# Attention and feed-forward kernel: SyncE issues other DMAs between a stack's stores and the loads that read them back, and the residual's load and store get steps of their own

## The chip, the cores and the metric

The kernel runs on one core of a Trainium2 chip. The metric is the device time of one execution in microseconds (us). Engines are named as in the profile: PE is TensorE, PEld its weight loads, DVE is VectorE, ACT is ScalarE, POOL is GpSimd, SP is SyncE, and SPq is a DMA that SP issues.

## The reference

The input `x` has 8 batches of 128 tokens with 512 features, and each batch has a context of the same shape. What is computed, cut to what matters:

```
q, k, v = layernorm(x) @ Wq.T + bq,  ctx @ Wk.T + bk,  ctx @ Wv.T + bv      # 16 heads, 8 wide, 4 components m
q, k, v = each + 0.1 * amp * einsum('bhsdi,hij->bhsdj', each, interference)
scores  = einsum('bhqdm,bhkdm->bhqkm', q, k) / sqrt(8)
out     = softmax(scores over k) applied to v, per head and component
x1      = x + out @ Wo.T + bo
y       = x1 + W_down( silu(layernorm(x1) @ W_gate.T) * (layernorm(x1) @ W_up.T) )   # inner size 1376
```

## The kernel before

Attention goes batch by batch. Each of the 8 batches has 8 steps on every engine; a step handles two heads (a pair). At step `g` PE computes the scores of pair `g` (line 820), DVE takes their row maxima (`mx`, L643), and PE computes the scores a second time for pair `g - 5`, transposed and with the maximum subtracted (L831), ACT takes the exponential (`PT`, L499), and PE multiplies with the values (L850). The second scores get the maximum through two rows of `Qst` that POOL fills by DMA (L454).

The scores read two "stacks" for each batch, `Kst` and `Qst`: the projected keys or queries (`kq`), transposed, split into a high and a low part (`kqH` on ACT, `kqL` on DVE) and laid out anew. The new layout is made through DRAM: SP stores three parts of 256 KB to `stack_scratch` (L359), waits until they have landed (L361), and reads four pieces of 192 KB back into the stack (L368). There are three buffers of each stack.

All other work of a batch is a list of jobs, placed on steps by `plan()`. `OPERANDS` gives steps counted from eight steps before a batch's first one (for example the norm, the transposes `xT`, the projections `proj`, the stacks `stack`); `SECOND` is the same for batch 1. `RESULTS` gives steps counted from a batch's first one: `norm_out` divides by the softmax sums, `resid` adds the output bias to the residual `xres` (DVE L732), `oT` transposes the attention's output (PE L918), `out` is its projection (PE L775) and its addition to `xres` (DVE L736), `stats2`, `norm2` and `x2T` are the second layer norm. `WITHIN` orders the jobs of one step. Every engine walks the same steps and takes, of each job, its own part, in that order; an engine waits in its own queue, so whatever stands behind a waiting instruction waits as well.

SP has no computation; it walks the same list and only waits and issues DMAs. In a batch's eight steps (numbered here by the step modulo 8) it does, before the change:

- step 0, job `out`: wait for L736, store `xres` to DRAM (L378).
- step 2, job `xT`: wait for the transposes on PE, load the next `xin` (L348).
- step 3, job `stack` of K: wait for `kqL`, three stores, wait for them to land, four loads; then job `x2T`: wait for `oTL`, two stores of 256 KB (L382).
- step 4, job `norm_out`, first half: load `x[b]` into `xres` (L375).
- step 5, job `stack` of Q, of the batch after: as for K.
- step 7, job `split_ctx`: load the next context `cin` (L345).

DVE's use of `xres` is the job `resid` on step 6 (L732): it waits for the load of step 4. Behind it on DVE stand the second half of `norm_out` (step 6) and the maxima of step 7.

After the attention the feed-forward part runs on PE from 359 us on (L775 for gate and up, L938 for down), with 22 blocks of 128 inner features, for two halves of the tokens.

Of the kernel before, what the change touches and what calls it, by code (L numbers as in the profile page):

```python
# [27 lines left out]
RING = 3  # L28
PTN = 4
TOK = 512  # L30
KW, QW, VW = range(3)
# [6 lines left out]
def region_last(r):  # L38
# [3 lines left out]

OPERANDS = dict(norm=-8, xn=-7, xT=-6, proj_q=-4, stack_q=-3, split_ctx=-1, proj_k=2, stack_k=3, proj_v=6)

SECOND = dict(norm=-2, xn=-1, xT=0, proj_q=1, stack_q=2)

RESULTS = dict(shift=(2, 4, 6, 8), norm_out_0=12, norm_out_1=14, resid=14, oT=15, out=16, stats2=17, norm2=18,
               x2T=19)  # L50

WITHIN = ("shift", "norm", "xn", "resid", "stats2", "norm2", "split_ctx", "stack", "norm_out", "proj", "xT", "oT",
          "out", "x2T")

PREPARE = dict(weights_v=-4, proj_v=-3, bias_v=-4, split_wo=-4, biasT=-4, bias_out=-1)

# [15 lines left out]
def plan():  # L72

    at = {}

    def place(step, *job):
        at.setdefault(max(step, FIRST), []).append(job)

    W = lambda w: [("W", w, k) for k in range(KB)]
    for job in (*W(KW), ("norm", 0), ("split_ctx", 0), ("bias", KW), ("xn", 0), ("proj", KW, 0), *W(QW), ("stack", KW, 0),  # L80
                ("xT", 0), ("bias", QW), ("proj", QW, 0), *W(VW)[:2], ("stack", QW, 0)):
        place(FIRST, *job)
    for job in W(VW)[2:]:
        place(PREPARE["weights_v"], *job)
    place(PREPARE["proj_v"], "proj", VW, 0)
    place(PREPARE["bias_v"], "bias", VW)
    place(PREPARE["split_wo"], "Wo")
    place(PREPARE["biasT"], "biasT")
    place(PREPARE["bias_out"], "bias_out")
    for b in range(B):  # L90
        t = PAIRS * b
        for u in range(GROUPS):
            place(t + RESULTS["shift"][u], "shift", b, u)
    for b in range(B):
        t = PAIRS * (b - 1)
        if b:
            early = OPERANDS if b > 1 else SECOND
            place(t + early["norm"], "norm", b)
            place(t + early["xn"], "xn", b)
            place(t + early["xT"], "xT", b)  # L100
            place(t + early["proj_q"], "proj", QW, b)
            place(t + early["stack_q"], "stack", QW, b)
            place(t + OPERANDS["split_ctx"], "split_ctx", b)
            place(t + OPERANDS["proj_k"], "proj", KW, b)
            place(t + OPERANDS["stack_k"], "stack", KW, b)
            place(t + OPERANDS["proj_v"], "proj", VW, b)
        t += PAIRS
        place(t + RESULTS["norm_out_0"], "norm_out", b, 0)
        place(t + RESULTS["norm_out_1"], "norm_out", b, 1)
        place(t + RESULTS["oT"], "oT", b)  # L110
        place(t + RESULTS["out"], "out", b)
        place(t + RESULTS["resid"], "resid", b)
        place(t + RESULTS["stats2"], "stats2", b)
        place(t + RESULTS["norm2"], "norm2", b)
        place(t + RESULTS["x2T"], "x2T", b)
    for j in range(EARLY):
        place(WEIGHTS["load"], "ffw_load", j)
        place(WEIGHTS["split"][j], "ffw", j)
    t = PAIRS * B
    place(t + BLOCKS["x2"], "x2_load", 0)  # L120
    place(t + BLOCKS["load"], "ffw_load", EARLY)
    for n in range(LEAD):
        place(t + BLOCKS["gate"][n], "gate", n)
        place(t + BLOCKS["up"][n], "up", n)
    place(t + BLOCKS["split"], "ffw", EARLY)
    for g, jobs in at.items():
        if g >= 0:
            jobs.sort(key=lambda j: WITHIN.index(j[0]) if j[0] in WITHIN else len(WITHIN))
    return range(FIRST, max(at) + 1), at


def build(nc, x, ctxT, Wq, Wk, Wv, WoT, bq, bk, bv, bo, mix, amp, WgT, WuT, WdT, out):
    steps, at = plan()
    NO_BANK = ("split_ctx", "norm", "xn", "resid", "stats2", "norm2", "Wo", "ffw", "ffw_load", "x2_load", "gate", "up")
    order = [j for g in steps for j in at.get(g, []) if j[0] not in NO_BANK]
    JOB = {j: n for n, j in enumerate(order)}

# [11 lines left out]
    with ExitStack() as ctx:  # L149
        sem = lambda n: ctx.enter_context(nc.semaphore(n))  # L150
        scr = nc.dram_tensor("stack_scratch", [2, 2, M, PARTS, DK, H, S], F32, kind="Internal").ap()
# [17 lines left out]
        Kst, Qst = [], []  # L169
# [18 lines left out]
        stats2 = sb("stats2", [P, 6])  # L188
# [10 lines left out]
        bias = [sb(f"bias{w}", [P, D]) for w in range(2)]  # L199
# [3 lines left out]
        xres = sb("xres", [P, D])  # L203
# [52 lines left out]
        stack_in = [[sem(f"stack_in{w}{i}") for i in range(RING)] for w in range(2)]  # L256
# [9 lines left out]
        nm_ready, rec_ready, on_ready, resid = sem("nm_ready"), sem("rec_ready"), sem("on_ready"), sem("resid")  # L266
# [15 lines left out]
        def since(eng, s, n):  # L282

            if n > 0:
                eng.wait_ge(s, n)

        def ended(eng, *j):

            if j[0] == "norm_out":
                eng.wait_ge(on_ready, 3 * j[1] + 1 + 2 * j[2])  # L290
            elif j in DONE:
                eng.wait_ge(dve_done, DONE[j])
            else:
                eng.wait_ge(act_done, ACTED[j])

        def multiplied(eng, *j):

            eng.wait_ge(job_ready, JOB[j] + 1)
# [9 lines left out]
        def _(sp):  # L308
# [30 lines left out]
            for g in steps:  # L339
                for j in at.get(g, []):  # L340
                    b = j[-1]
                    if j[0] == "split_ctx" and b + 1 < B:

                        sp.wait_ge(low_ctx, b + 1)
                        sp.dma_start(cin[:, :, :], ctxT[b + 1].rearrange("(k p) t -> p k t", p=P)).then_inc(c_in, 16)  # L345
                    if j[0] == "xT" and b + 1 < B:
                        multiplied(sp, *j)
                        sp.dma_start(xin[:, :], x[b + 1]).then_inc(x_in, 16)  # L348
                    if j[0] == "stack":
                        w = j[1]  # L350
                        ended(sp, *j)
                        r = b % RING
                        st = (Kst, Qst)[w][r]
                        own = scr[w, b % 2]
                        if b >= 2:

                            sp.wait_ge(stack_in[w][(b - 2) % RING], 16 * M * ((b - 2) // RING + 1))
                        for part, src in enumerate(((kqH, kqL, kqH), (kqH, kqH, kqL))[w]):
                            sp.dma_start(own[:, part].rearrange("m d h t -> (d h) m t"),  # L359
                                         src[w][:, :, :].bitcast(F32)).then_inc(stack_written[w], 16)  # L360
                        sp.wait_ge(stack_written[w], 16 * PARTS * (b + 1))  # L361
                        if b < RING:
                            sp.wait_ge(ones_set, min(b, 1) + (b == 2) + 1)
                        else:

                            sp.wait_ge(b_ready, PAIRS * (b - RING + 1))
                        for m in range(M):
                            sp.dma_start(st[SLOT * m:SLOT * m + RROWS, :, :].rearrange("p h t -> p (h t)").bitcast(F32),  # L368
                                         own[m].rearrange("s d h t -> (s d) (h t)")).then_inc(stack_in[w][r], 16)
                    if j[0] == "norm_out" and j[2] == 0:  # L370
                        b = j[1]

                        since(sp, x2n_ready, b)
                        since(sp, x1_written, 16 * b)
                        sp.dma_start(xres[:, :], x[b]).then_inc(xres_in, 16)  # L375
                    if j[0] == "out":
                        ended(sp, *j)
                        sp.dma_start(x1d[b], xres[:, :]).then_inc(x1_written, 16)  # L378
                    if j[0] == "x2T":
                        ended(sp, *j)  # L380
                        for p, src in enumerate((oTH, oTL)):
                            sp.dma_start(x2d[p, :, :, b * S:b * S + S], src[:, :, :].bitcast(F32)  # L382
                                         ).then_inc(x2_written, 16)
                    if j[0] == "ffw_load":
                        if b == 0:

                            ended(sp, "proj", VW, B - 1)
                        load_weights(b)
                    if j[0] == "x2_load":

                        sp.wait_ge(b_ready, PAIRS * (B - 1))
                        sp.wait_ge(x2_written, 32 * 4)
                        load_x2(0)
# [598 lines left out]
```

## Time and profile before

| what | value |
|---|---|
| device time, three runs | 538.8, 540.15 (median), 541.67 us |
| the profiled execution's own time | 535.39 us |
| its span, first to last instruction | 533.6 us |
| mean granted TensorE clock | 0.914 of full speed |
| PE busy | 458.9 us, 86% of the span |
| DVE busy | 268.8 us, 50% |
| ACT busy | 173.0 us, 32% |
| attention: from the start to the last `x2T` | 359 us |
| feed-forward part | 174.6 us |

The span is counted from the first instruction to the last; the device time also holds what lies around them (1.8 us in the profiled execution). A row of the trace in order of time has its start, its length, the engine, the line and the operation, the tiles written and read, how many instructions are merged in it, and in brackets how long the engine sat idle before it and what ended that. A granted clock of 1.00 is 2.4 GHz, one of 0.50 is 1.2 GHz.

### The profile page before, as it was taken

Reading aid. Unit: us, or ns where it says so; the run is one execution under the profiler, and the core shown is the slowest. Engines: PE = TensorE matmul, PEld = TensorE weight load, DVE = VectorE, ACT = ScalarE, POOL = GpSimd, SP = SyncE. Lnnn points to the kernel's source line nnn. Section 1 sums busy time; section 2 is a strip of 40 time slices with the busy share of each in tenths; the row PEclk is TensorE's granted clock in tenths of the full one; section 3 lists DMA queues with packets and bytes.
Section 4 is the critical chain, followed back from the end, with each engine's and each line's share of the span. In section 5 each row is a group of like instructions: output and inputs, shape, how many; then the busy total and the mean of one; then the engine's idle time right before and its main releaser. Section 6 shows DMA issues by size and latency. Waiting matters only on the chain.

```text
span 533.6 us, 9086 instructions
## 1 busy us (share of the span) xinstructions
PE 458.9 (86%) x3596; PEld 353.3 (66%) x3596; DVE 268.8 (50%) x523; ACT 173.0 (32%) x373; POOL 55.8 (10%) x98
## 2 busy tenths in 40 slices
PE   4784886998789897797887788769999999999997
PEld 4672664666566675575665566548888878888885
DVE  3664564668567673665563781352345324222223
ACT  3340143444435444244343563222243211111110
POOL 6001111122020220120210111000000000000000
PEclk9997796999989989689897659978999999999999
DMA  8463276473745727426351762209325004000002
GB/s 239 176 177 99 61 192 149 114 184 95 192 102 149 188 82 194 112 61 182 82 137 46 210 211 81 60 20 314 120 78 163 2 0 157 2 0 1 1 1 79
DMA packets 68394, 60.20 MB, mean 113 GB/s; under 512 B 7200, under 2 KB 56352, under 8 KB 66816
## 3 DMA queue, kind: packets, MB, share of 16 engines
q1 hardware_dynamic: 66304, 59.08, 39.6%
q0 software_dynamic: 2048, 0.54, 0.5%
q8 instruction: 29, 0.48, 0.4%
q14 instruction: 13, 0.11, 0.1%
HBM read 38.09 MB, written 20.97 MB: 111 GB/s over the span
## 4 chain that ended last, share of the span: by engine, by line
PE 58%; DMA 17%; issue 9%; DVE 8%; SPq 5%; ACT 2%; POOL 0%; POOLq 0%; ACTq 0%; DVEq 0%
PE PS L775 32%; PE PS L938 12%; DMA xres<-in_x_dram 6%; PE PS L820 5%; DMA stack_scratch<-kqH 5%; PE PS L850 4%; DVE mx L643 3%; SPq L368 2%; DMA Qst<-nmT 1%; DMA stack_scratch<-kqL 1%; SPq L359 1%; SPq L382 1%; DMA Kst<-stack_scratch 1%; PE PS L870 1%; DMA Qst<-stack_scratch 1%
## 5 line engine op out<-in xcount | busy, mean ns | idle before, releaser
L499 ACT ACTIVATE PT<-PS 128x512 f32<-128x512 f32 x128 | 69.4, 594 | 99.5 <-PE PS L831 99.4
L643 DVE TENSOR_REDUCE mx<-PS 128x4 f32<-128x512 f32 x128 | 82.1, 683 | 15.5 <-PE PS L820 14.7
L820 PE MATMUL PS<-Kst,Qst 24*128 24x128 f32 x512 | 62.3, 324 | 31.1 <-DVE mx L643 18.2
L820 PEld LDWEIGHTS PS<-Kst,Qst 24*128 24x128 f32 x512 | 43.2, 207 | 58.8 <-DVE mx L643 21.7
L831 PE MATMUL PS<-Qst,Kst 26*128 26x128 f32 x512 | 61.8, 322 | 1.5 <-ACT PT L499 1.2
L454 POOL DMA_DIRECT2D Qst<-nmT x64 | 36.6, 576 | 194.6 <-ACT nmT L463 194.6
L626 DVE SCALAR_TENSOR_TENSOR hu<-th,PS 128x512 f32<-128x512 f32 (+1 forms) x22 | 15.1, 687 | 69.7 <-ACT th L484 69.7
L831 PEld LDWEIGHTS PS<-Qst,Kst 26*128 26x128 f32 x512 | 42.6, 205 | 3.8 <-issue 1.4
L850 PE MATMUL PS<-PT,Vpad 128*32 128x128 f32 x1024 | 43.7, 314 | 0.0
L484 ACT ACTIVATE th<-PS 128x512 f32<-128x512 f32 (+1 forms) x22 | 13.1, 597 | 74.6 <-PE PS L775 74.6
L938 PE MATMUL PS<-dH,hH 128*128 128x512 f32 (+1 forms) x88 | 35.1, 399 | 1.7 <-DVE oTL L602 1.7
L775 PE MATMUL PS<-x2H,uH 128*128 128x512 f32 (+1 forms) x88 | 35.2, 400 | 0.0
L938 PE MATMUL PS<-dL,hH 128*128 128x512 f32 (+1 forms) x88 | 35.0, 398 | 0.0
L471 ACT ACTIVATE hH<-hf 128x512 fp32r<-128x512 f32 (+1 forms) x22 | 13.9, 632 | 65.0 <-DVE hf L631 65.0
L775 PE MATMUL PS<-x2L,uH 128*128 128x512 f32 (+1 forms) x88 | 34.9, 397 | 0.0
L938 PE MATMUL PS<-dH,hL 128*128 128x512 f32 (+1 forms) x88 | 34.8, 395 | 0.0
L775 PE MATMUL PS<-x2H,uL 128*128 128x512 f32 (+1 forms) x88 | 34.8, 395 | 0.0
L775 PE MATMUL PS<-x2H,gH 128*128 128x512 f32 (+1 forms) x88 | 34.5, 392 | 0.0
L775 PE MATMUL PS<-x2L,gH 128*128 128x512 f32 (+1 forms) x88 | 34.3, 390 | 0.0
L775 PE MATMUL PS<-x2H,gL 128*128 128x512 f32 (+1 forms) x88 | 34.3, 390 | 0.0
L775 PE MATMUL PS<-WH,cH 128*128 128x512 f32 x64 | 28.8, 449 | 5.2 <-ACT nmT L463 2.9
L850 PEld LDWEIGHTS PS<-PT,Vpad 128*32 128x32 f32 x1024 | 29.9, 124 | 4.4 <-ACT PT L499 0.3
(106 smaller groups left out, 776.9 us busy)
## 6 DMA issues: line engine op xcount, KB each, us to landing
stack_scratch<-kqH SPq DMA_DIRECT2D x32, 256.0 KB, 4.3
Kst<-stack_scratch SPq DMA_DIRECT2D x32, 192.0 KB
Qst<-stack_scratch SPq DMA_DIRECT2D x32, 192.0 KB
stack_scratch<-kqL SPq DMA_DIRECT2D x16, 256.0 KB, 4.1
fin<-in_WgT_dram SPq DMA_DIRECT2D x10, 256.0 KB, 3.2
fin<-in_WuT_dram SPq DMA_DIRECT2D x10, 256.0 KB, 3.6
fin<-in_WdT_dram SPq DMA_DIRECT2D x10, 256.0 KB, 3.7
xin<-in_x_dram SPq DMA_DIRECT2D x8, 256.0 KB, 2.8
```

The source lines that it names most:

```text
L368: sp.dma_start(st[SLOT * m:SLOT * m + RROWS, :, :].rearrange("p h t -> p (h t)").bitcast(F32), own[m].rearrange("s d h t -> (s d) (h t)")) ...
L454: pool.dma_start(Qst[j[1] % RING][RROWS + p:P:SLOT, 4 * u:4 * u + 4, :].bitcast(F32), nmT[q % 2][4 * M * p:4 * M * (p + 1), :].bitcast(F32 ...
L471: act.activation(hH[n % 2][0:mj, :], hf[0:mj, :], ACT.Copy).then_inc(hH_ready, 1)
L484: act.activation(th[0:mj, :], PS[0:mj, n % 2, :], ACT.Tanh, scale=0.5).then_inc(th_ready, 1)
L499: act.activation(PT[e % PTN][:, k, :, :], PS[:, 2 + k, :].rearrange("p (c t) -> p c t", c=4), ACT.Exp, scale=DK ** -0.5).then_inc(exp_read ...
L626: dve.scalar_tensor_tensor(out=hu[0:mj, :], in0=th[0:mj, :], scalar=1.0, in1=PS[0:mj, n % 2, :], op0=ALU.add, op1=ALU.mult).then_inc(hu_re ...
L643: dve.tensor_reduce(mx[:, 2 * k:2 * k + 2, 2 * i:2 * i + 2], PS[:, k, :].rearrange("p (m h t) -> p m h t", m=2, h=2), AX.X, ALU.max, negat ...
L775: last = pe.matmul(out_, lhs(l, i), rhs(r, i), start=(k == 0), stop=(k == 3 * n - 1))
L820: last = pe.matmul(PS[:, bank, (2 * half + h) * S:(2 * half + h + 1) * S], Q[r0:r0 + RROWS, 2 * i + h, :], K[r0:r0 + RROWS, 2 * i + h, :], ...
L831: last = pe.matmul(PS[:, 2 + bank, (2 * (1 - half) + h) * S:(2 * (1 - half) + h + 1) * S], K[r0:r0 + SROWS, 2 * k + h, :], Q[r0:r0 + SROWS ...
L850: last = pe.matmul(PS[32 * m:32 * m + 32, 4 + rg % 2, 0:S], Vpad[b % 2][:, h, m, :], PT[v % PTN][:, m // 2, 2 * (m % 2) + h % 2, :], start ...
L938: last = pe.matmul(PS[:, 4 + t, :], a[n % 2][0:mj, t * S:t * S + S], c[j][0:mj, :], start=(j == 0 and k == 0), stop=(j == FB - 1 and k == 2))
```

## The change

A stack's job on SP is divided into `stack` (the three stores) and a new job `stack_load` (wait for their landing, four loads), which is placed one step later for K and two steps later for Q (one step for batch 1's Q). The load of `xres` leaves `norm_out` (step 12 of a batch) for a job `xres` on step 11; the store of `xres` leaves `out` (step 16) for a job `x1` on step 17. In `WITHIN` the three new jobs stand ahead of `stack`, and so ahead of `xT` and `x2T`. None of them has a part on an engine other than SP.

```diff
-OPERANDS = dict(norm=-8, xn=-7, xT=-6, proj_q=-4, stack_q=-3, split_ctx=-1, proj_k=2, stack_k=3, proj_v=6)
+OPERANDS = dict(norm=-8, xn=-7, xT=-6, proj_q=-4, stack_q=-3, load_q=-1, split_ctx=-1, proj_k=2, stack_k=3, load_k=4, proj_v=6)
-SECOND = dict(norm=-2, xn=-1, xT=0, proj_q=1, stack_q=2)
+SECOND = dict(norm=-2, xn=-1, xT=0, proj_q=1, stack_q=2, load_q=3)
-RESULTS = dict(shift=(2, 4, 6, 8), norm_out_0=12, norm_out_1=14, resid=14, oT=15, out=16, stats2=17, norm2=18,
+RESULTS = dict(shift=(2, 4, 6, 8), norm_out_0=12, norm_out_1=14, xres=11, resid=14, oT=15, out=16, x1=17, stats2=17, norm2=18,
-WITHIN = ("shift", "norm", "xn", "resid", "stats2", "norm2", "split_ctx", "stack", "norm_out", "proj", "xT", "oT",
-          "out", "x2T")
+WITHIN = ("shift", "norm", "xn", "resid", "stats2", "norm2", "split_ctx", "stack_load", "xres", "x1", "stack",
+          "norm_out", "proj", "xT", "oT", "out", "x2T")
...
@@ SP's queue
                         for part, src in enumerate(((kqH, kqL, kqH), (kqH, kqH, kqL))[w]):
                             sp.dma_start(own[:, part].rearrange("m d h t -> (d h) m t"),
                                          src[w][:, :, :].bitcast(F32)).then_inc(stack_written[w], 16)
+                    if j[0] == "stack_load":
+                        w = j[1]
+                        r = b % RING
+                        st = (Kst, Qst)[w][r]
                         sp.wait_ge(stack_written[w], 16 * PARTS * (b + 1))
...
-                    if j[0] == "norm_out" and j[2] == 0:
-                        b = j[1]
+                    if j[0] == "xres":
 
                         since(sp, x2n_ready, b)
                         since(sp, x1_written, 16 * b)
                         sp.dma_start(xres[:, :], x[b]).then_inc(xres_in, 16)
-                    if j[0] == "out":
-                        ended(sp, *j)
+                    if j[0] == "x1":
+                        ended(sp, "out", b)
                         sp.dma_start(x1d[b], xres[:, :]).then_inc(x1_written, 16)
```

## Rows read from the trace of the kernel before

**Rows 1.** The page: busy time by engine, and the chain that ended last, by line.

```profile
PE 458.9 (86%) x3596; PEld 353.3 (66%) x3596; DVE 268.8 (50%) x523; ACT 173.0 (32%) x373; POOL 55.8 (10%) x98
PE PS L775 32%; PE PS L938 12%; DMA xres<-in_x_dram 6%; PE PS L820 5%; DMA stack_scratch<-kqH 5%; PE PS L850 4%; DVE mx L643 3%; SPq L368 2%; DMA Qst<-nmT 1%; DMA stack_scratch<-kqL 1%; SPq L359 1%; SPq L382 1%; DMA Kst<-stack_scratch 1%; PE PS L870 1%; DMA Qst<-stack_scratch 1%
```

**Rows 2.** The waits: who waited for whom, us in total, times, longest.

```profile
DVE xres L732 <- DMA xres<-in_x_dram: 26.9, 6, 7.1
PE PS L918 <- DVE on L723: 12.5, 6, 3.6
```

**Rows 3.** SP's queue in order of time, 164 to 176 us, then two DVE rows.

```profile
164.39 0.37 SPq L359 DMA_DIRECT2D stack_scratch<-kqH  x1
...
165.46 0.54 SPq L359 DMA_DIRECT2D stack_scratch<-kqH  x1
168.60 1.55 SPq L368 DMA_DIRECT2D Kst<-stack_scratch  x4
170.19 0.52 SPq L382 DMA_DIRECT2D x_scratch<-oTH  x1
...
171.49 0.62 SPq L375 DMA_DIRECT2D xres<-in_x_dram  x1
...
158.40 0.62 DVE L743 TENSOR_SCALAR on<-xres,mv,rstd 128x512 f32<-128x512 f32 x1
177.00 0.69 DVE L732 TENSOR_TENSOR xres<-xres,bob 128x512 f32<-128x512 f32 x1 [3.17 <-DMA xres<-in_x_dram]
```

**Rows 4.** DMA issues: size of one, median us from issue to landing.

```profile
xin<-in_x_dram SPq DMA_DIRECT2D x8, 256.0 KB, 2.8
xres<-in_x_dram SPq DMA_DIRECT2D x8, 256.0 KB, 6.1
```

**Rows 5.** PE in order of time: waits of the batch at 145, 214 and 345 us.

```profile
145.58 0.63 PE L918 MATMUL PS<-ident,on 128*128 128x128 f32 x4 [1.43 <-DVE on L723]
146.89 0.33 PE L820 MATMUL PS<-Kst,Qst 24*128 24x128 f32 x2 [0.68 <-DVE mx L643]
214.48 1.09 PE L918 MATMUL PS<-ident,on 128*128 128x128 f32 x4 [3.03 <-DVE on L723]
215.79 0.47 PE L820 MATMUL PS<-Kst,Qst 24*128 24x128 f32 x2 [0.22 <-DVE mx L643]
345.55 0.72 PE L918 MATMUL PS<-ident,on 128*128 128x128 f32 x4 [3.59 <-DVE on L723]
```

**Rows 6.** Stretches: length, busy us of engines, granted clock, DMA share, GB/s.

```profile
119.00:153.30 34.30, 29.43 (x339) 21.54 (x342) 22.36 (x48) 14.60 (x35) 5.67 (x10) 0.95 0.58 147
153.30:184.90 31.60, 27.75 (x340) 20.29 (x342) 22.36 (x48) 14.35 (x35) 5.67 (x10) 1.00 0.52 142
184.90:223.80 38.90, 32.89 (x338) 23.98 (x342) 22.45 (x48) 14.59 (x35) 5.67 (x10) 0.82 0.52 133
223.80:259.60 35.80, 30.77 (x342) 22.49 (x342) 21.35 (x46) 14.84 (x35) 5.11 (x9) 0.90 0.46 121
259.60:293.60 34.00, 27.52 (x322) 19.90 (x320) 18.62 (x41) 12.89 (x32) 5.12 (x9) 0.85 0.30 80
```

**Rows 7.** The same for a stretch of low clock, and the feed-forward part.

```profile
149.20:151.20 2.00, 2.00 (x8) 1.61 (x7) 1.18 (x4) 0.55 (x2) 1.06 (x2) 0.50 0.88 190
359.00:533.60 174.60, 170.97 (x744) 139.58 (x744) 58.84 (x89) 35.33 (x61) 0.00 (x0) 0.99 0.22 70
```

**Rows 8.** Batch 1's K stack: SP's queue and the PE row that waited for it.

```profile
67.82 0.36 SPq L348 DMA_DIRECT2D xin<-in_x_dram  x1
68.23 0.43 SPq L359 DMA_DIRECT2D stack_scratch<-kqH  x1
...
76.04 1.53 SPq L368 DMA_DIRECT2D Kst<-stack_scratch  x4
82.89 0.33 PE L820 MATMUL PS<-Kst,Qst 24*128 24x128 f32 x2 [3.85 <-DMA Kst<-stack_scratch]
```

**Rows 9.** PE at 180 us: the first scores of a batch.

```profile
180.03 0.33 PE L820 MATMUL PS<-Kst,Qst 24*128 24x128 f32 x2 [0.68 <-DVE mx L643]
```

More of the change, by code:

```diff
@@ L79, in plan @@
     W = lambda w: [("W", w, k) for k in range(KB)]
-    for job in (*W(KW), ("norm", 0), ("split_ctx", 0), ("bias", KW), ("xn", 0), ("proj", KW, 0), *W(QW), ("stack", KW, 0),
-                ("xT", 0), ("bias", QW), ("proj", QW, 0), *W(VW)[:2], ("stack", QW, 0)):
+    for job in (*W(KW), ("norm", 0), ("split_ctx", 0), ("bias", KW), ("xn", 0), ("proj", KW, 0), *W(QW), ("stack", KW, 0), ("stack_load", KW, 0),
+                ("xT", 0), ("bias", QW), ("proj", QW, 0), *W(VW)[:2], ("stack", QW, 0),
+                ("stack_load", QW, 0)):
         place(FIRST, *job)
@@ L102, in plan @@
             place(t + early["stack_q"], "stack", QW, b)
+            place(t + early["load_q"], "stack_load", QW, b)
             place(t + OPERANDS["split_ctx"], "split_ctx", b)
@@ L105, in plan @@
             place(t + OPERANDS["stack_k"], "stack", KW, b)
+            place(t + OPERANDS["load_k"], "stack_load", KW, b)
             place(t + OPERANDS["proj_v"], "proj", VW, b)
@@ L109, in plan @@
         place(t + RESULTS["norm_out_1"], "norm_out", b, 1)
+        place(t + RESULTS["xres"], "xres", b)
+        place(t + RESULTS["x1"], "x1", b)
         place(t + RESULTS["oT"], "oT", b)
@@ L133, in build @@
     steps, at = plan()
-    NO_BANK = ("split_ctx", "norm", "xn", "resid", "stats2", "norm2", "Wo", "ffw", "ffw_load", "x2_load", "gate", "up")
+    NO_BANK = ("split_ctx", "norm", "xn", "resid", "stats2", "norm2", "Wo", "ffw", "ffw_load", "x2_load", "gate", "up",
+               "stack_load", "xres", "x1")
     order = [j for g in steps for j in at.get(g, []) if j[0] not in NO_BANK]
@@ L351, in _ @@
                         ended(sp, *j)
-                        r = b % RING
-                        st = (Kst, Qst)[w][r]
                         own = scr[w, b % 2]
@@ L368, in _ @@
                             sp.dma_start(st[SLOT * m:SLOT * m + RROWS, :, :].rearrange("p h t -> p (h t)").bitcast(F32),
-                                         own[m].rearrange("s d h t -> (s d) (h t)")).then_inc(stack_in[w][r], 16)
-                    if j[0] == "norm_out" and j[2] == 0:
-                        b = j[1]
+                                         scr[w, b % 2, m].rearrange("s d h t -> (s d) (h t)")
+                                         ).then_inc(stack_in[w][r], 16)
+                    if j[0] == "xres":
                         since(sp, x2n_ready, b)
```

## The prediction

> **What bounds the kernel now.** I began with busy times and the chain [rows 1]. PE is busy for 458.9 of 533.6 us, so a change of DMA order can only give back PE's idle time and time at a low clock. The chain holds a transfer that has no place in a PE-bound kernel: 6% of it (32 us) is the load of `xres`. The second view is the waits: DVE's L732 waited for that load 6 times, 26.9 us in all [rows 2]. The third is SP's queue, which says why it was late: SP has the K stack's stores, 2.6 us of waiting for them, four loads and the two `x2T` stores ahead of it, so a load that needs only `norm2` of the batch before (on DVE at 158.40) is issued at 171.49 [rows 3]. It then lands in 6.1 us, where the same 256 KB into `xin`, issued on a quieter queue, take 2.8 us [rows 4].
>
> A stall of DVE isn't yet time on the path, since PE has a value projection and a step's scores queued meanwhile. PE's rows give the part that comes through: it waits for `on` (the `norm_out` queued behind L732) ahead of L918, then for the maxima ahead of L820 [rows 5].
>
> The feed-forward part has PE busy for 170.97 of 174.60 us at clock 0.99 [rows 7]; no part of the change is in it, and I count nothing for it.
>
> **The change part by part.**
>
> 1. *Load of `xres` ahead of the K stack's stores (step 3, was 4).* SP reaches it behind the `xin` load of step 2. It needs `norm2`, done at 159.0, and the K stores were issued from 164.39 on, so it goes out in between, 0.6 us of issue in a queue that is idle there [rows 3]. It lands 3 to 6 us later [rows 4], by 170. L732 started at 177.00 after 3.17 us of idling, so it could start at 173.8. The wait goes in all six batches. What PE gets back: the waits for `on` are 12.5 us in 6 [rows 2], of which 3.59 belongs to the last batch, after the attention's scores, where L732 doesn't wait [rows 5]; that leaves 8.9. The waits of L820 right behind these are 0.68 and 0.22 in the two batches shown [rows 5]; the six are three of 0.68 and three of 0.22 or 0.23, 2.7 us. Sum 11.6 us. What is late next, once L732 doesn't wait: `oTL`, since ACT copies `cH` before `oTH` at that place; I take 0.2 us for each of 6 batches off. Left: 10.4 us.
>
> 2. *The clock.* It is lower where PE idles. From length and mean granted clock, time at 1.2 GHz in a stretch is 2 x (1 - clock) x length: 3.4, 0, 14.0, 7.2 and 10.2 us in the five batches [rows 6]. The batch with the shortest PE wait behind the stall (1.09 us) is the one at full clock; the longest (3.25 us) has 14.0 us of low clock, which shows in the row itself, as L918 takes 1.09 us there against 0.63 [rows 5], and a stretch just after the stall at 145 us has clock 0.50 [rows 7]. Half speed costs PE at most half of this time: 34.8 / 2 = 17.4 us. Bounds: 0 (it all stays, at other places) and 17.4. PE has other waits in each batch which may start such stretches too, and not all of the time at 1.2 GHz lies behind a stall; I take the middle, 8.7 us. The five stretches check it: the one with full clock and a 1.09 us wait is 31.60 us [rows 6], so 30.5 without. Four at 30.5 against 140.6 now is 18.6, and the fifth, which has fewer projections, 34.0 - 2.65 - 2.5 = 28.8, gives 5.2. That is 23.8 as the most that these stretches would give with nearly all the clock back; my terms 1 and 2 make 19.1.
>
> 3. *K: four loads a step later, the two `x2T` stores ahead of them.* Cover: the stack is needed at the batch's first scores, 180.03 now [rows 9] and about 178.9 with the 1.1 us of this batch gone. How long the loads take, this stretch doesn't show; the nearest row is batch 1's: issued at 76.04, PE released at 82.89, 6.85 us [rows 8]. From 168.60 that gives 175.5. The x2T stores ahead (512 KB, at the 190 GB/s of a busy stretch [rows 7], 2.8 us) make it 178.3 if they are wholly in front, 175.5 if they fit in while SP waits for the landing. Slack is 0.6 to 3.4 us: hidden, cost 0. Bounds 0 and what a late stack costs (below).
> The row for the load of `xres` behind such traffic is 6.1 us against 2.8 [rows 4]; the same delay can now meet the K loads. The Trainium skill (DMA: Bandwidth & Descriptors, section on queues, rings and completion order) says that on each DMA engine the descriptors of one issuing queue are consumed in ring order; by that the x2T stores are wholly in front of the K loads, which is the 178.3 us of the sum above and speaks against this part of the change, and the trace's 6.1 us agrees with it.
>
> 4. *Q: stores on step 5, loads on step 7 behind `cin`.* These loads serve the batch after next: a batch and more of slack. SP no longer waits there with nothing to issue; what that frees, `cin` and the `xres` store, wasn't waited for. Cost 0; from below and above 0.5 us, since the DMAs share the engines.
>
> 5. *Store of `xres` a step later.* Read back only in the feed-forward part, and the next load of `xres`, which must wait for it, is two steps later. Cost 0.
>
> 6. *Start.* For batch 1 PE waits 3.85 us for K [rows 8]. The `xin` load that stood between Q's loads and K's stores (0.36 us) is now issued while SP waited, so K's stores go out 0.4 us sooner: gain 0.4, bounds 0 and 1 (less traffic in front). In the first list of jobs nothing changes its place.
>
> Instructions added or removed: none, on any engine.
>
> Sum: 10.4 + 8.7 + 0.4 = 19.5 us. From the profiled execution's own 535.4 that makes 515.9. The three timed runs lie higher, with a median of 540.15; I take the difference of 4.7 as the clock's luck in that execution and subtract from the median: 520.7 us.
>
> **The rivals.**
>
> A. *The waits go, the clock doesn't come back.* Gain 10.4 + 0.4, perhaps less 1 to 3 when the low clock falls on denser work: about 530. For it: the batch before the longest stall has time at 1.2 GHz without an idle time as long. Against: the batch at full clock ran its whole 31.6 us on the same mix of work [rows 6].
>
> B. *All of the clock comes back as well*: at most 10.4 + 17.4 + 0.4 = 28.2, so 512, and by the check on the stretches 23.8 + 0.4, so 516. Against: PE's other waits per batch stay, and the fourth batch has 7.2 us of low clock behind only 2.3 us of wait.
>
> C. *The K stack comes late; this ends slower.* K's loads stand behind `x2T`, and PE stops at L820 on each batch's first step. Slack is 0.6 to 3.4 us. Each us beyond it costs six or seven times, and the idle PE loses clock as it does behind L732 now, so about 1.7 us for each (8.7 of clock on 11.6 of idle in terms 1 and 2). The gain of 19.5 is used up when the loads land 19.5 / (6.5 x 1.7) = 1.8 us after their slack, at about 181; at 1 us beyond that the time is 540 + 11 = 551. For it: batch 1's K stack is late today, and its stores took 7 us to land behind other loads [rows 8]. Against: that needed 768 KB in front, here it is 512 KB of which most moves while SP waits.
>
> D. *It doesn't do what it says.* The load of `xres` stays late, as `norm2`, or SP's wait for it, comes later than the stack's stores: 540. Against: 158.40 and 164.39 in [rows 3] are 5 us apart, and no wait ahead of it in SP's queue is for something later.
>
> **How the numbers follow.** The forecast (waits gone, about half the clock back) 0.60; A 0.25; B 0.05; C 0.05; D 0.05. The time is that of the likeliest, 520.7, called 521. The range holds the forecast, A with part of its gain lost to new waits (533), and reaches to B (511). Half a per cent, 2.7 us, is about what a measurement of this kernel can tell from no change. Faster by more: 0.60 + 0.25 + 0.05 = 0.90. Within: D, 0.05. Slower: C, 0.05.
>
> **What would show it.** Right, if L732's wait for the load is gone from the waits (under 2 us), L918's wait for `on` falls to the last batch's 3.6 us, the load of `xres` is issued ahead of K's stores and lands in about 3 us, the attention ends near 340 and not 359 us, and the batches' stretches are 30 to 32 us at a clock over 0.93. Step 3 is wrong if PE waits for `Kst` at more than batch 1. Term 2 is wrong if the batches' clocks stay near 0.85 with the waits gone; that would be rival A. The whole is wrong if the stretches stay near 34 us with L732 no longer waiting: then something else was late just behind it.

## The result and the profile after the change

The changed kernel took 516.9 us (median of four runs, 514.8 to 522.0), beside 540.9 us for the kernel before (four runs, 538.8 to 546.5): ratio 0.9555, 95% interval 0.9453 to 0.9656. Timed again with the first experiments, the same kernel stood at 0.9658 (0.9590 to 0.9727) against a kernel before of 538.3 us. Both intervals hold 0.96, a gain of about 21 us; the forecast was 521 us. The profiled execution of after took 517.5 us, that of before 535.4.

Page of after, busy time by engine and the chain that ended last, by line. The kernel's lines have moved by eight on these engines: L740 is resid, L926 the transposes `oT`, L828 the first scores, L783 the projections.

```profile
PE 453.8 (88%) x3596; PEld 349.8 (68%) x3596; DVE 268.8 (52%) x523; ACT 172.1 (33%) x373; POOL 55.7 (11%) x98
PE PS L783 38%; PE PS L946 12%; PE PS L828 7%; PE PS L858 5%; DVE mx L651 3%; DMA stack_scratch<-kqL 2%; PE PS L839 1%; DMA Qst<-nmT 1%; DMA stack_scratch<-kqH 1%; DMA Kst<-stack_scratch 1%; DMA Qst<-stack_scratch 1%; PE PS L878 1%; DVE kqL L610 1%; ACT PT L507 1%; PE PS L926 1%
```

The load of `xres`, 6% of the chain in [rows 1], isn't in the chain any more, and the PE lines have taken its share. PE's busy time is 5 us shorter with the same instructions, and the mean granted clock is 0.924 against 0.914.

Waits of after: who waited for whom, us in total, times, longest.

```profile
PE PS L828 <- DVE mx L651: 14.2, 16, 1.3
PE PS L926 <- DVE on L731: 3.6, 1, 3.6
PE PS L828 <- DMA Kst<-stack_scratch: 3.2, 1, 3.2
```

Against [rows 2], L740 has no row for the `xres` load, and L926 waits once, in the last batch, where it did before. The wait of L828 for the maxima fell from 18.2 to 14.2 us.

SP's queue of after, 159 to 169 us, in order of time, then the DVE row of resid in that batch.

```profile
159.33 0.36 SPq L354 DMA_DIRECT2D xin<-in_x_dram  x1
159.79 0.38 SPq L383 DMA_DIRECT2D xres<-in_x_dram  x1
162.99 0.38 SPq L363 DMA_DIRECT2D stack_scratch<-kqH  x1
...
164.92 0.56 SPq L390 DMA_DIRECT2D x_scratch<-oTH  x1
165.52 0.72 SPq L390 DMA_DIRECT2D x_scratch<-oTL  x1
167.26 1.70 SPq L376 DMA_DIRECT2D Kst<-stack_scratch  x4
...
172.32 0.68 DVE L740 TENSOR_TENSOR xres<-xres,bob 128x512 f32<-128x512 f32 x1
```

The order is the one that was expected: `xres` goes out 3 us ahead of the K stores, where in [rows 3] it came 7 us after the first of them, and resid starts with no wait.

DMA issues of after: size, and median us to landing. It was 6.1 us for `xres` in [rows 4].

```profile
xres<-in_x_dram SPq DMA_DIRECT2D x8, 256.0 KB, 3.0
```

The stretches of the five batches of after: length, busy us of the engines, clock, DMA share, GB/s, to be laid beside [rows 6]; the last row is the feed-forward part, beside [rows 7].

```profile
118.40:149.00 30.60, 27.69 (x339) 20.27 (x342) 22.46 (x48) 14.24 (x35) 5.66 (x10) 1.00 0.60 158
149.00:182.50 33.50, 30.59 (x342) 22.46 (x342) 22.38 (x49) 14.48 (x35) 5.67 (x10) 0.90 0.55 145
182.50:214.60 32.10, 29.18 (x338) 21.34 (x340) 22.36 (x48) 14.49 (x35) 5.67 (x10) 0.95 0.57 151
214.60:245.20 30.60, 27.69 (x339) 20.28 (x342) 21.52 (x45) 14.24 (x35) 5.11 (x9) 1.00 0.60 154
245.20:275.00 29.80, 26.16 (x318) 19.06 (x322) 18.49 (x40) 12.64 (x32) 5.12 (x9) 0.89 0.35 92
340.90:515.70 174.80, 171.50 (x744) 139.90 (x744) 58.83 (x89) 35.33 (x61) 0.00 (x0) 0.99 0.22 70
```

The five stretches together are 156.6 us against 174.6, 18 us less, which is the whole difference of the two spans (533.6 and 515.7). The feed-forward part is 174.8 against 174.6 us. Not every batch gained: the second stretch was 31.6 us at full clock before and is 33.5 us at 0.90 after.

The profiled executions of e4_xres_late (731 us, PE at 1.2 GHz nearly throughout) and of e9_overlap_k1 (1389 us) were disturbed, so no row of theirs is used, and every ratio below is formed from the undisturbed executions of both kernels alone, so that it isn't the quotient of the two medians.

### The profile page after: what moved, and what is told of

It is laid out like the page before. It is cut to its first block, busy times and chain, and to the rows that moved or that the text cites. A ratio compares the mean times of both kernels' runs of the same rounds, so it can differ in the third digit from the quotient of the medians.

```text
span 515.7 us, 9086 instructions
## 1 busy us (share of the span) xinstructions
PE 453.8 (88%) x3596; PEld 349.8 (68%) x3596; DVE 268.8 (52%) x523; ACT 172.1 (33%) x373; POOL 55.7 (11%) x98
## 4 chain that ended last, share of the span: by engine, by line
PE 68%; issue 9%; DMA 9%; DVE 8%; ACT 3%; SPq 2%; POOL 0%; POOLq 0%; ACTq 0%; DVEq 0%
PE PS L783 38%; PE PS L946 12%; PE PS L828 7%; PE PS L858 5%; DVE mx L651 3%; DMA stack_scratch<-kqL 2%; PE PS L839 1%; DMA Qst<-nmT 1%; DMA stack_scratch<-kqH 1%; DMA Kst<-stack_scratch 1%; DMA Qst<-stack_scratch 1%; PE PS L878 1%; DVE kqL L610 1%; ACT PT L507 1%; PE PS L926 1%
## 5 line engine op out<-in xcount | busy, mean ns | idle before, releaser
L828 PE MATMUL PS<-Kst,Qst 24*128 24x128 f32 x512 | 61.8, 322 | 27.3 <-DVE mx L651 14.2
L828 PEld LDWEIGHTS PS<-Kst,Qst 24*128 24x128 f32 x512 | 42.8, 205 | 54.4 <-DVE mx L651 20.2
L858 PE MATMUL PS<-PT,Vpad 128*32 128x128 f32 x1024 | 42.5, 308 | 0.0
L783 PE MATMUL PS<-x2H,uH 128*128 128x512 f32 (+1 forms) x88 | 35.1, 399 | 0.0
L783 PE MATMUL PS<-x2L,uH 128*128 128x512 f32 (+1 forms) x88 | 35.0, 398 | 0.0
L783 PE MATMUL PS<-x2H,uL 128*128 128x512 f32 (+1 forms) x88 | 34.8, 396 | 0.0
L783 PE MATMUL PS<-x2H,gH 128*128 128x512 f32 (+1 forms) x88 | 34.5, 392 | 0.0
L783 PE MATMUL PS<-x2H,gL 128*128 128x512 f32 (+1 forms) x88 | 34.3, 390 | 0.0
L783 PE MATMUL PS<-x2L,gH 128*128 128x512 f32 (+1 forms) x88 | 34.3, 390 | 0.0
L783 PE MATMUL PS<-WH,cH 128*128 128x512 f32 x64 | 29.4, 460 | 4.9 <-ACT nmT L471 2.5
L639 DVE SCALAR_TENSOR_TENSOR hf<-hu,PS 128x512 f32<-128x512 f32 (+1 forms) x22 | 15.1, 688 | 33.2 <-PE PS L783 30.8
```

The source lines that it names most:

```text
L639: dve.scalar_tensor_tensor(out=hf[0:mj, :], in0=hu[0:mj, :], scalar=0.5, in1=PS[0:mj, 2 + n % 2, :], op0=ALU.mult, op1=ALU.mult).then_inc( ...
L783: last = pe.matmul(out_, lhs(l, i), rhs(r, i), start=(k == 0), stop=(k == 3 * n - 1))
L828: last = pe.matmul(PS[:, bank, (2 * half + h) * S:(2 * half + h + 1) * S], Q[r0:r0 + RROWS, 2 * i + h, :], K[r0:r0 + RROWS, 2 * i + h, :], ...
L858: last = pe.matmul(PS[32 * m:32 * m + 32, 4 + rg % 2, 0:S], Vpad[b % 2][:, h, m, :], PT[v % PTN][:, m // 2, 2 * (m % 2) + h % 2, :], start ...
```

## The experiments

Theory 1: the load of `xres` came late; it held DVE at resid, and behind resid stood `norm_out` and the maxima that PE needed; nothing else of the change matters. Its rivals: dividing the stacks' stores and loads frees SP and is part of the gain; the store of `xres` has a part; the time is a matter of DMA traffic. Ratios are to the kernel before on the same chip (medians 538.3, 538.0 and 539.1 us in the three groups of runs).

**The changed kernel again.**

> The changed kernel once more, as the measure for the others of this chip. Both theories: 515 to 519 us, 0.955 of before. Only the profiled executions are 18 us apart while the medians are 24 us apart; if the profiled execution of before was a lucky one, the ratio here stays near 0.955, if the medians were an accident of few runs it comes nearer to 0.966.

Measured: 518.84 us, ratio 0.9658 (0.9590 to 0.9727). The first comparison's 24 us were partly the spread of four runs; over both, the gain is 18 to 24 us, and the 17.9 us between the two profiled executions are no outlier.

**Only the moves of `xres`.** Edit of the changed kernel:

```diff
-            place(t + early["load_q"], "stack_load", QW, b)
-            place(t + OPERANDS["load_k"], "stack_load", KW, b)
...
-                    if j[0] == "stack_load":
-                        w = j[1]
+                    if j[0] == "stack":
                         r = b % RING
```

> The load and the store of xres have their new steps, but each stack's loads follow its stores directly, as before. Theory 1 (only the late load of xres cost time, by holding DVE at resid): the whole gain is here, 515 to 520 us, and L732 has no wait for the load. Theory 2 (the division of stores and loads frees SP, and that is a good part of the gain): at most half of the gain, 528 us or more.

Measured: 517.82 us, ratio 0.9668 (0.9612 to 0.9723); the changed kernel beside it had 0.9658. The whole gain is here, and the division of stores and loads, which is most of the diff, adds nothing that can be measured. The waits of this kernel have no row for L736 and the load. A stretch of it:

```profile
117.30:147.90 30.60, 27.68 (x338) 20.26 (x342) 22.45 (x48) 14.24 (x35) 5.67 (x10) 1.00 0.54 150
```

That is the 30.6 us of the changed kernel's full-clock batches; four batches in a row had this length.

**Only the load of `xres`.** As the last, with `x1=16` for `x1=17`.

> As the one with only xres moved, but the store of xres stays on step 16: only its load has a step of its own. Theory 1: the store has no part in the gain, 515 to 520 us. Theory 2 (SP standing in the wait for the out addition held up the xin load or the stacks): 522 us or more.

Measured: 518.72 us, ratio 0.9658 (0.9595 to 0.9721). The store's place doesn't matter.

**Only the division.** Edit of the changed kernel:

```diff
-RESULTS = dict(..., xres=11, ..., x1=17, ...)
+RESULTS = dict(..., xres=12, ..., x1=16, ...)
```

> Stores and loads of a stack are divided, but xres is loaded on step 12 and stored on step 16, as before. The load of xres then stands behind the K loads and no longer behind x2T, goes out some 1.3 us sooner and lands about 175.5 in the batch where L732 could start at 173.8. Theory 1: L732 waits 1 to 3 us a batch; PE has some 2 us of queued work to cover it, so most of the gain is here too, 518 to 526 us. Theory 2: the same time as the changed kernel within 2 us, as the division is what counts.

Measured: 530.57 us, ratio 0.9898 (0.9842 to 0.9954). Neither expectation was met: it gives about a third of the gain, not most of it. Waits of this kernel, as above, then SP's queue:

```profile
DVE xres L740 <- DMA xres<-in_x_dram: 19.1, 6, 4.9
PE PS L828 <- DVE mx L651: 17.3, 20, 1.3
PE PS L926 <- DVE on L731: 6.1, 5, 3.6
...
166.44 0.37 SPq L363 DMA_DIRECT2D stack_scratch<-kqH  x1
...
168.50 0.56 SPq L390 DMA_DIRECT2D x_scratch<-oTH  x1
169.11 0.78 SPq L390 DMA_DIRECT2D x_scratch<-oTL  x1
170.86 1.93 SPq L376 DMA_DIRECT2D Kst<-stack_scratch  x4
172.89 0.36 SPq L383 DMA_DIRECT2D xres<-in_x_dram  x1
```

L740 waits 19.1 us in six, more than the 1 to 3 us a batch that I expected. PE's queued work hides most of that (the wait for `on` is 2.5 us above the last batch's 3.6, against 8.9 before, and the wait for the maxima 3.1 us above the changed kernel's), but not all, and what is left costs time. The expectation also had the queue wrong: the `x2T` stores are still ahead of `xres`. But they now go out while SP would have stood waiting for the stack's stores, so `xres` is issued 6.5 us after the first K store and not 7.1, and it lands in 5.8 us (median) and not 6.1. That the division's gain comes through this shorter wait fits the 26.9 us that became 19.1; no run shows it alone.

**The load of `xres` later still.** Edit: `xres=13` for `xres=11` in the changed kernel.

> The changed kernel with the load of xres on step 13, behind the Q stack's stores, and all else as changed. Theory 1 (the time is PE's idle behind the late xres, and each us of that costs about 1.8 us with the clock): the load goes out at about 172.8 and lands near 178 where L732 could start at 173; L732 waits 4 to 6 us a batch, PE 2 to 3 us, in six batches, so 24 to 30 us above the changed kernel, 540 to 550 us. Theory 2 (what SP does in between counts for part of the gain): clearly under 540 us, as the stacks stay divided.

> The kernel with the load of xres on step 13 once more, for a look at an undisturbed execution: 525 to 528 us as timed. That is 13 us below what I had expected. If L732 still waits 4 to 6 us a batch and PE 2 to 3, the price of PE's idle time is below 1 us per us here; if PE waits about 1 us a batch, the price of 1.8 holds and the waits were what I had wrong, as the load lands sooner than thought when no K loads or x2T stores are ahead of it.

Measured: 526.93 us, ratio 0.9873 (0.9782 to 0.9965), and 529.46 us for the single execution of e4_again. The 540 to 550 us were wrong, first because the kernel isn't what I took it for. SP's queue in e4_again:

```profile
168.90 1.76 SPq L376 DMA_DIRECT2D Kst<-stack_scratch  x4
170.75 0.36 SPq L383 DMA_DIRECT2D xres<-in_x_dram  x1
172.97 0.93 SPq L363 DMA_DIRECT2D stack_scratch<-kqH  x2
```

In one step `WITHIN` puts `xres` ahead of `stack`, so on step 13 it still goes out before Q's stores, where it stood in the kernel with only the division. The two are one experiment made twice, apart from the store's step: resid waits 20.8 and 19.1 us, and both take 8 to 13 us more than the changed kernel. Second, of the two cases of e4_again neither came out as written: resid waits 3.5 us a batch, PE is idle for 71.9 us in all against 61.9 in the changed kernel, 1.7 us a batch, and a microsecond of that cost 0.8 to 1.2 us (8.1 us between the medians, 11.9 between the profiled spans) and not 1.8.

**Resid a step later, SP as before.** Edit of the kernel before, one number:

```diff
-RESULTS = dict(shift=(2, 4, 6, 8), norm_out_0=12, norm_out_1=14, resid=14, oT=15, out=16, stats2=17, norm2=18,
+RESULTS = dict(shift=(2, 4, 6, 8), norm_out_0=12, norm_out_1=14, resid=15, oT=15, out=16, stats2=17, norm2=18,
```

> The kernel before, SP's queue untouched, with only DVE's resid (L732) moved from step 14 to step 15, where it stands behind the second half of norm_out and behind the maxima of step 7. The load of xres stays as late as before. Theory 1 (the load's lateness cost time only by what was queued behind L732 on DVE): the waits of PE for on and for the maxima go and most of the gain is here, 517 to 524 us, though SP is as before. Theory 2 (SP's queue or the DMA traffic itself has to be as in the changed kernel): 532 us or more.

Measured: 517.06 us, ratio 0.9568 (0.9490 to 0.9646). SP's queue, the late load (issued 7.2 us after the first K store, median landing 5.9 us) and its traffic are those of the kernel before, and the gain is whole. Waits, one batch's rows in order of time, and a stretch as above:

```profile
PE PS L820 <- DVE mx L643: 15.8, 15, 2.4
PE PS L918 <- DVE on L723: 3.0, 1, 3.0
DVE xres L732 <- DMA xres<-in_x_dram: 2.2, 1, 2.2
...
161.37 0.37 SPq L359 DMA_DIRECT2D stack_scratch<-kqH  x1
...
168.56 0.61 SPq L375 DMA_DIRECT2D xres<-in_x_dram  x1
...
171.48 0.19 DVE L723 TENSOR_TENSOR on<-PS,rec 128x32 f32<-128x32 f32 x1
...
176.10 0.69 DVE L732 TENSOR_TENSOR xres<-xres,bob 128x512 f32<-128x512 f32 x1
...
119.40:150.30 30.90, 27.94 (x342) 20.33 (x338) 22.34 (x49) 14.24 (x35) 5.67 (x10) 1.00 0.56 147
```

The load lands as late as ever, but `on` is finished at 171.7, while the load issued at 168.6 is still under way by its median, and resid follows at 176.1 with no wait. So DMA traffic and SP's order are out as causes: the time was lost because DVE stood at resid while `norm_out` and the maxima stood behind it. The edit took two things away at once, the work behind the wait and nearly all of the wait (2.2 us of 26.9 are left), so it doesn't show what an equally long wait would cost with nothing urgent behind it.

**K's loads late.** Edit: `load_k=6` for `load_k=4` in the changed kernel, so that they stand behind the Q stack's stores.

> K's four loads on step 6, behind the Q stack's stores, not on step 4. They are issued some 5 us later and land at about 181 where PE needs them at 178. Theory 1 (the slack of the K stack is 0.6 to 3.4 us, and idle PE costs about 1.75 times its length): PE waits 3 to 5 us for Kst in each of seven batches, 545 to 575 us. Theory 2 (the stack has much more slack than that): within 5 us of the changed kernel.

Measured: 560.88 us, ratio 1.0475 (1.0393 to 1.0556). This is rival C of the prediction made to happen. Waits, then SP's queue and the PE row that it released:

```profile
PE PS L828 <- DMA Kst<-stack_scratch: 23.8, 6, 5.0
...
194.00 0.56 SPq L363 DMA_DIRECT2D stack_scratch<-kqL  x1
194.66 2.31 SPq L376 DMA_DIRECT2D Kst<-stack_scratch  x4
...
202.70 0.47 PE L828 MATMUL PS<-Kst,Qst 24*128 24x128 f32 x2 [3.42 <-DMA Kst<-stack_scratch]
```

From issue to PE's release it took 8.0 us here, and 8.0 to 9.0 in the six batches, with 768 KB of Q stores ahead. In the changed kernel the loads went out at 167.26 and PE's first scores were at 177.63, 10.4 us later. If they took no longer there, the slack was at least 1.4 to 2.4 us: an estimate, inside the 0.6 to 3.4 us of the prediction. The run also prices PE's idle time: 20.6 us more of this wait (23.8 against 3.2) cost 42 us by the medians and 44 by the ratios (0.0817 x 538.3), 2.0 to 2.1 us for each. Between the two profiled executions the 42.9 us are 21.0 us of idle PE and 21.9 us of longer busy time. From the kernel before to the changed one it was 18 to 24 us for 12.9 us of PE's waits (8.9 for `on`, 4.0 for the maxima), 1.4 to 1.9 for each.

**Does the last batch's low clock come from sparse work?** From the last V projection on, the kernels looked at run 31 to 34 us at a mean clock of 0.55 to 0.6. Edit of the kernel with only the moves of `xres`; the added products are discarded:

```diff
                         pe.wait_ge(nm_ready, 2 * (GROUPS * j[1] + j[2]) + 2)
+                        if j[1] == B - 1:
+                            last_k = Kst[(B - 1) % RING]
+                            for _ in range(8):
+                                pe.matmul(ps, last_k[:, 0, :], last_k[:, 0:4, :].rearrange("p h t -> p (h t)"),
+                                          start=True, stop=True)
```

> Stack loads directly behind the stores and xres on its new steps, and ahead of each of the last batch's four shift transposes eight matmuls of 512 columns and 128 rows into the bank that the transpose then overwrites; their result isn't used. They add 4 x 8 x 0.23 = 7.4 us of PE work at 2.4 GHz. The stretch from the last V projection on ran at a mean clock of 0.55 to 0.6 in every kernel so far, though PE idled little there. Theory A (what PE lacks there is dense full matmuls, not only the absence of idle): the clock of that stretch rises over 0.8, the 30 to 34 us of the stretch lose up to 8 us and gain 7: within 3 us of the kernel without them. Theory B (the clock doesn't care for them): 7 to 13 us slower.

Measured: 523.63 us, ratio 0.9827 (0.9755 to 0.9900), 6 us more than without by the medians and 9 by the ratios. The stretch without the filler, and with it:

```profile
273.50:307.40 33.90, 27.50 (x281) 19.71 (x278) 21.25 (x45) 16.79 (x37) 5.11 (x9) 0.55 0.53 167
```

```profile
272.80:310.60 37.80, 31.31 (x314) 22.85 (x310) 21.30 (x46) 16.20 (x37) 5.12 (x9) 0.77 0.47 149
...
L915 PE MATMUL PS<-Kst 128*128 128x512 f32 x32 | 12.9, 571 | 0.4 <-DVE nm L658 0.4
```

The clock did rise, from 0.55 to 0.77, below the 0.8 that theory A asked for, and the added work cost more than that gave: the added products take 12.9 us of the 31.3 that PE was busy, so the rest of the stretch's work took about 18.4 us where it took 27.5. PE was busy for 81% of the stretch without them and for 83% with them, so the share of idle time doesn't explain the clock. Which property of the added work does, this run doesn't show; bought with useless work the clock is a loss.

**K's projection on step 1.** PE waits 1.32 or 1.33 us for the maxima once per batch, on the one step that has no other work for PE. That row and the wait's total, in the kernel with only the moves of `xres`:

```profile
119.45 0.33 PE L824 MATMUL PS<-Kst,Qst 24*128 24x128 f32 x2 [1.32 <-DVE mx L647]
...
PE PS L824 <- DVE mx L647: 15.4, 15, 2.1
```

Edit of that kernel:

```diff
-            place(t + OPERANDS["proj_k"], "proj", KW, b)
+            place(t + (1 if b > 1 else 2), "proj", KW, b)
```

> As the one with only xres moved, but from batch 2 on the K projection is on step 1, which has no PE job, not on step 2. PE waits 1.33 us for the maxima once per batch, between steps 1 and 2. If that wait is only the chain scores, maxima, scores with nothing else for PE: the projection covers it in six batches and the step it leaves waits less than it did, as xT and the stacks' transposes are still there: 3 to 7 us faster, 511 to 515 us. If the wait moves one step on: same time within 1 us.

Measured: 511.04 us, ratio 0.9555 (0.9470 to 0.9640); without the edit it was 0.9668. The wait's row and a stretch:

```profile
PE PS L824 <- DVE mx L647: 6.8, 10, 1.3
...
119.50:149.00 29.50, 27.92 (x342) 20.34 (x342) 22.41 (x49) 14.24 (x35) 5.68 (x10) 1.00 0.57 156
```

The maxima cost 6.8 us and not 15.4, the 1.33 us row is gone from all batches but the last, and a batch at full clock takes 29.5 us and not 30.6: the wait was covered, not moved. The 6 to 7 us are a little less certain than that, as the two intervals overlap (0.9470 to 0.9640 and 0.9612 to 0.9723).

**Batch 1's K stack.** Two tries at PE's wait for it, which is 2.8 to 5.1 us in the profiled executions of most of these kernels, but was 0.7 us in that of the kernel with only the moves of `xres`. First K ahead of Q, on that kernel:

```diff
-            place(t + OPERANDS["proj_k"], "proj", KW, b)
-            place(t + OPERANDS["stack_k"], "stack", KW, b)
+            place(t + (OPERANDS["proj_k"] if b > 1 else 0), "proj", KW, b)
+            place(t + (OPERANDS["stack_k"] if b > 1 else 1), "stack", KW, b)
```

> As the one with only xres moved, but batch 1's K stack is projected on step 0 and stored and loaded on step 1, ahead of Q, not behind it. PE waited for that stack 0.7 to 3.9 us at batch 1's first step, and 10 us at 1.2 GHz follow. If the order of the two stacks sets it: the wait is gone or under 1 us, 2 to 6 us faster. If the DMA engines are full in that stretch (203 GB/s) and the second stack, now Q, is as late: same time within 1.5 us.

Measured: 521.22 us, ratio 0.9779 (0.9707 to 0.9851): no gain, perhaps a loss. The wait for `Kst` is gone, but PE now waits 3.7 us for `kq` at the transposes.

```profile
PE PS L909 <- DVE kq L704: 3.7, 1, 3.7
...
54.08 0.99 PE L904 MATMUL PS<-ident,xin 128*128 128x128 f32 x4
55.09 0.36 SPq L351 DMA_DIRECT2D xin<-in_x_dram  x1
57.79 0.69 DVE L619 BATCH_NORM_STATS2 stats<-xin 128x6 f32<-128x512 f32 x1 [7.61 <-DMA xin<-in_x_dram]
58.81 0.68 DVE L704 TENSOR_TENSOR kq<-PS,bias 128x512 f32<-128x512 f32 x1
```

It is the pattern of this case in another place. On PE the K projection now stands ahead of the transposes of `xin`, SP loads the next `xin` only behind these (at 55.09, where it was 49.67), DVE stands 7.61 us at the statistics that need it (2.41 before this edit), and `kq` is queued behind them.

Second, on the changed kernel with K's projection on step 1, batch 1's Q loads behind the K stores (`load_q=4` in `SECOND`):

> The changed kernel with K's projection on step 1 from batch 2 on (6 us faster by itself) and batch 1's Q loads on step 4, behind the stores of batch 1's K stack, so that those stores don't stand behind 768 KB of Q loads. If the K stack's stores then land in 3.5 us rather than 6 to 7: PE's wait of 3 to 5 us for batch 1's K is gone or under 1 us, 506 to 510 us. If the Q loads are now what is late, or the DMA engines are simply full there: 510 to 513 us, as with the projection alone.

Measured: ratio 0.9497 (0.9421 to 0.9572). It is the fastest ratio of all, but the interval holds that of the projection alone (0.9555), and its profile can't be used, so whether the wait for K went is open. Of the two versions this one is clear of the changed kernel's 0.9658 (0.9590 to 0.9727); the projection alone overlaps it a little.

## Why the prediction was right, and where it wasn't

*Where the time goes.* Right. The attention ends at 340.9 us (forecast: near 340), and the feed-forward part is unchanged.

*Terms 1 and 2, waits and clock, 10.4 and 8.7 us.* The mechanism of the waits was right, and e10_resid_step15 shows it without any change on SP. The sizes can be checked on the page of each profiled execution, as a span is PE's busy time and its idle time:

| kernel | span | PE busy | PE idle |
|---|---|---|---|
| before | 533.6 us | 458.9 | 74.7 |
| changed | 515.7 us | 453.8 | 61.9 |
| e1_xres_only | 518.1 us | 457.2 | 60.9 |
| e7_load_only | 518.7 us | 452.8 | 65.9 |
| e10_resid_step15 | 516.3 us | 451.1 | 65.2 |

From before to the changed kernel PE's idle time fell by 12.8 us and its busy time, with the same instructions, by 5.1. Over the four kernels without the stall it is 8.8 to 13.8 us of idle time, 11.2 on average, and 1.7 to 7.8 us of busy time, 5.2 on average. So term 1 was about right, a little low for the changed kernel itself: PE's waits for `on` and for the maxima fell by 8.9 and 4.0, 12.9 us, where I had counted 11.6 and then taken off 1.2 us for `oTL`, which I expected to be late next. That deduction failed: the waits of after have no row of L783 for `oTL`. The batches at full clock take 30.6 us, as the check on the 31.60 us stretch had it (30.5). Term 2 was too large, 8.7 for some 5 us. The two misses partly cancel, and that the sum came so near is in part luck.

By the prediction's formula, time at 1.2 GHz in the five stretches is now 0, 6.7, 3.2, 0 and 6.6 us, 16.5 against 34.8. Half of the difference, 9.2 us, is the most that it can give; the middle of the bounds was a choice for want of a better reason. The prediction's sign for it, stretches of 30 to 32 us at a clock over 0.93, wasn't met by the second and the last (33.5 us at 0.90, 29.8 at 0.89), and three of the five still have time at 1.2 GHz, which is why rival B didn't happen. And the argument that tied low clock to the long stall doesn't hold batch by batch, as the second stretch fell from full clock to 0.90 when its stall went, with no wait of PE in it longer than 1.33 us. What starts these dips stays open.

*Term 3, K's loads.* Right: PE waits for `Kst` in batch 1 alone, and by e3_k_loads_late the slack is at least 1.4 to 2.4 us. The x2T stores land sooner than before, in 4.0 us and not 5.3 and 6.1. The prediction's latest landing put these stores wholly in front of K's loads, at 2.8 us for 512 KB. In e3_k_loads_late, with 768 KB of Q stores ahead, the loads took 8.0 to 9.0 us from issue to PE's release, 1.2 to 2.2 more than the 6.85 of [rows 8], where the same way of counting (768 KB at the 190 GB/s of [rows 7]) adds 4.1 us. That they are later behind the stores is what the ring order of the Trainium skill (DMA: Bandwidth & Descriptors, section on queues, rings and completion order) would have, where the descriptors of one issuing queue are consumed in order on each DMA engine; the size shows that stores wholly in front are a pessimistic bound.

*Terms 4 and 5.* Right, with e1_xres_only and e7_load_only: no difference in either.

*Term 6, the start, 0.4 us.* Too small to be seen. PE's wait for batch 1's K fell from 3.85 to 3.2 us, but it is 0.7, 4.9 and 5.1 us in the profiled executions of e1_xres_only, e7_load_only and e5_projk_step1, which all have one order of DMAs there.

*The step from the profiled execution to the median.* This was a guess: I subtracted the gain from the median, as if 4.7 us of luck stayed. The profiled execution of after is 0.6 us above its median, that of before 5.5 below the median of four, so the first comparison shows 24 us where the profiled pair shows 17.9, and the second 19.5 (538.3 to 518.8), beside a forecast of 19.5.

*Rivals.* A and D didn't occur. C did when forced. At 3.4 to 5 us of wait in six batches it cost 2.0 to 2.1 us per us, where the prediction had put 1.7.

*What the prediction didn't say.* It credited the gain to the right part, but it didn't ask for the smallest edit: one number on DVE does what the whole diff does.

## What to carry to other kernels

When an engine waits for a late transfer, look first at what is queued behind that wait on the engine: putting the waiting instruction behind the work that others need is as good as making the transfer early, and here it is one number and not a new order of DMAs. Count the gain by the idle time of the bounding engine that comes through, and take what the clock gives back as a range; a wait of 19 us in total still cost 8 to 13 us after the bounding engine's queued work had hidden most of it. Two jobs placed a step apart in a list stand where the order within a step puts them; read an experiment's queue in its trace before its time.

## What the runs showed of the hardware

A microsecond of PE idle in the attention part cost more than itself in most pairs of runs, but not at a fixed price: 2.0 from the changed kernel to e3_k_loads_late (42.9 us of span for 21.0 of idle time, the rest a longer busy time of the same instructions), 1.4 from the changed kernel to the one before, and 0.8 to 1.2 for e4_xres_late. And the share of idle time doesn't settle the clock: in the stretch from 273.5 us on PE was busy for 27.5 of 33.9 us, 81%, at a mean clock of 0.55, and with 32 more matmuls of 512 columns over all rows for 31.3 of 37.8 us, 83%, at 0.77. Likewise the second stretch, 88% busy at the full clock before [rows 6], is 91% busy at 0.90 after the change.
